# Scan stage: skip term and following states one slot later; attention: set-up weights on two queues, values by block pairs

## The edit

The skip term moves from slot 6 to slot 7, states 0 to 3 each one slot later (3 joins 4 in slot 10), and state 6 moves from slot 11 to slot 12, where 7 is; all others stay. In attention's set-up the loads of the second half of the weights are issued by ScalarE's queue, ahead of its constants, and those of the first half by SyncE's. The fill of two rows of KS[0] moves ahead of VectorE's wait for the weights. Values are made for block m of both halves in one product with 64 columns (13 products an image, each of two passes, instead of 25), and VectorE takes each bank in two copies, one for each half.

```diff
-    SKIP_AT = 6
+    SKIP_AT = 7
                 def states(n):
-                    return (0, 0, 0, 0, 0, 0, 1, 2, 3, 4, 5, 7, 8, 9, 10, 12)[n]
+                    return (0, 0, 0, 0, 0, 0, 0, 1, 2, 3, 5, 6, 8, 9, 10, 12)[n]
...
-    VCUT = 16
+    VCUT = 8
...
-        return out + [("V0", 1), ("V1", 1)]
+        return out + [("V0", 2), ("V1", 2)]
...
+        def load_half(queue, half):
+            cols = slice(64 * half, 64 * half + 64)
+            for dst, src in ((raw[0:64, 0, half, cols], d["L0_ffn_wq"]), (raw[64:96, 0, half, cols], d["L0_ffn_wk"]),
+                             (raw[0:64, 1, half, cols], d["wq_rotated"]), (raw[64:96, 1, half, cols], d["wk_rotated"]),
+                             (raw[0:32, 2, half, cols], d["L0_ffn_wv"]),
+                             (ln1[64 * half:64 * half + 64, :], d["L0_ffn_ln1_w"].rearrange("(c a) -> c a", a=1))):
+                queue.dma_start(dst, src).then_inc(weights_in, 16)
...
                 sp.wait_ge(su_dve, 1)
-                for half in range(2):
...
-                for h in range(NH):
-                    load(raw_o[:, 32 * h:32 * h + D], d["L0_ffn_wo"][:, D * h:D * h + D])
+                load_half(sp, 0)
+                for h in range(2):
+                    load_out(sp, h)
...
                 def values(t, where, i):
                     open_task(t, where)
-                    for n in range(VCUT * i, min(VCUT * i + VCUT, NB)):
-                        half, m = n // HALF, n % HALF
-                        o = (n - VCUT * i) * NKV * D
-                        mm = pe.matmul(MI[:, o:o + NKV * D], T[:, m, :], w_v[:, half, :], start=True, stop=True)
+                    for m in range(VCUT * i, min(VCUT * i + VCUT, HALF)):
+                        o = (m - VCUT * i) * 2 * NKV * D
+                        mm = pe.matmul(MI[:, o:o + 2 * NKV * D], T[:, m, :], w_v[:].rearrange("p h n -> p (h n)"),
+                                       start=True, stop=True)
                     mm.then_inc(mi_w, 1)
...
             @block.scalar
             def _(act):
                 act.dma_start(ident[:], d["ident"]).then_inc(weights_in, 16)
+                act.wait_ge(su_dve, 1)
+                load_half(act, 1)
+                for h in range(2, NH):
+                    load_out(act, h)
                 for dst, name in ((identb, "ident_bf16"), (mask_q, "mask_queries"), (den_sel, "sum_selector")):
                     act.dma_start(dst[:], d[name]).then_inc(consts_in, 16)
...
                 first_moment(1, 1)
+                dve.memset(KS[0][96:98], 1.0)
                 dve.wait_ge(su_pe, 1)
                 dve.wait_ge(weights_in, WEIGHTS)
...
-                def take_v(t, par, i):
+                def take_v(t, bank, par, i):
                     dve.wait_ge(mi_w, t.made)
-                    a, z = VCUT * i, min(VCUT * i + VCUT, NB)
-                    dve.tensor_copy(V[par][:, a:z, :, 0:D],
-                                    MI[:, 0:(z - a) * NKV * D].rearrange("p (n k e) -> p n k e", k=NKV, e=D)).then_inc(mi_r, 1)
+                    for half in range(2):
+                        a, z = VCUT * i, min(VCUT * i + VCUT, (HALF, NB - HALF)[half])
+                        both = bank[:, 0:(z - a) * 2 * NKV * D].rearrange("p (n a k e) -> p n a k e", a=2, k=NKV, e=D)
+                        dve.tensor_copy(V[par][:, half * HALF + a:half * HALF + z, :, 0:D], both[:, :, half]).then_inc(mi_r, 1)
...
-                dve.memset(KS[0][96:98], 1.0)
```

More of the change, by code:

```diff
@@ L1202, in image_tasks @@
                         if s == V0 + 2 * i:
-                            out.append((f"V{i}", 1))
+                            out.append((f"V{i}", 2))
                 if e == MTS[j] and not (last and j == NJ - 1):
@@ L1336, in stack_part, with load_out @@
                                     parts[half][KPART[a]][r:r + D, 0:n]).then_inc(done, 16)
+        def load_half(queue, half):
[5 more added lines that the diff above has]
+                queue.dma_start(dst, src).then_inc(weights_in, 16)
+        def load_out(queue, h):
+            queue.dma_start(raw_o[:, 32 * h:32 * h + D], d["L0_ffn_wo"][:, D * h:D * h + D]).then_inc(weights_in, 16)
         with nc.Block() as block:
@@ L1342, in _ @@
                     sp.dma_start(X0[:, a:z, :], h2r[a * P:z * P, :].rearrange("(n p) c -> p n c", p=P)).then_inc(half_in[h], 16)
-                def load(dst, src):
-                    sp.dma_start(dst, src).then_inc(weights_in, 16)
                 sp.wait_ge(su_dve, 1)
-                for half in range(2):
[L1348 to L1354, removed]
-                for h in range(NH):
-                    load(raw_o[:, 32 * h:32 * h + D], d["L0_ffn_wo"][:, D * h:D * h + D])
+                load_half(sp, 0)
+                for h in range(2):
+                    load_out(sp, h)
                 def load_x(b):
@@ L1451, in project_half, with value @@
                               T[rows].rearrange("p m t -> p (m t)")[:, c0:c0 + n], start=True, stop=True).then_inc(mi_w, 1)
-                def value(n):
-                    i = n // VCUT
+                def value(m):
+                    i = m // VCUT
                     t = Task("pro", 0, f"V{i}")
-                    if n % VCUT == 0:
+                    if m % VCUT == 0:
                         open_first(t)
-                    half, m = n // HALF, n % HALF
-                    o = (n - VCUT * i) * NKV * D
-                    mm = pe.matmul(pro_bank(t)[:, o:o + NKV * D], T[:, m, :], w_v[:, half, :], start=True, stop=True)
-                    if n % VCUT == VCUT - 1 or n == NB - 1:
+                    o = (m - VCUT * i) * 2 * NKV * D
+                    mm = pe.matmul(pro_bank(t)[:, o:o + 2 * NKV * D], T[:, m, :], w_v[:].rearrange("p h n -> p (h n)"),
+                                   start=True, stop=True)
+                    if m % VCUT == VCUT - 1 or m == HALF - 1:
                         mm.then_inc(mi_w, 1)
@@ L1631, in _ @@
                     tile(0, 0, j, n)
-                    if FIRST_V <= at < FIRST_V + NB:
+                    if FIRST_V <= at < FIRST_V + HALF:
                         value(at - FIRST_V)
@@ L1869, in image @@
                                     if s == V0 + 2 * i + 1:
-                                        take_v(Task(where, b, f"V{i}"), 1 - par, i)
+                                        take_v(Task(where, b, f"V{i}"), MI, 1 - par, i)
                             if e == MTS[j] + 1 and not (last and j == NJ - 1):
@@ L1926, in _ @@
                     if at == FIRST_V + VCUT:
-                        first_v(0)
-                    if at == FIRST_V + NB:
-                        first_v(1)
+                        take_v(Task("pro", 0, "V0"), pro_bank(Task("pro", 0, "V0")), 0, 0)
+                    if at == FIRST_V + HALF:
+                        take_v(Task("pro", 0, "V1"), pro_bank(Task("pro", 0, "V1")), 0, 1)
                     if at == FIRST_MT + 2:
```

## The computation

```python
# scan, for each of 128 channels d and 16 states n
h = exp(dt * A) * h + dt * B_t * u_t
y = einsum('bdn,bn->bd', h, C_t)           # sum over the 16 states
y = (y + D_param * xc) * silu(z)           # D_param * xc is the skip term
# attention: 8 images, 64 channels, 4 query heads, 2 key/value heads of 16
t = rmsnorm(layernorm(x)) * ln1_w
q, k, v = t @ wq.T, t @ wk.T, t @ wv.T     # q and k are then rotated (rope)
```

## Baseline

| | |
|---|---|
| time, median of 3 | 7006.05 us |
| profiled execution, its own time | 7014.46 us |
| its span | 7012.7 us |
| TensorE busy | 6299.5 us (90%) |
| VectorE busy | 5615.6 us (80%) |
| ScalarE busy | 4039.5 us (58%) |
| GpSimd busy | 3341.3 us (48%) |
| granted TensorE clock, mean | 0.967 |

### One profiled run, no edit

The page is one execution under the profiler, slowest core; times in us unless marked ns, Lnnn a source line. Parts: engine busy times, 40 slices in busy tenths (PEclk is TensorE's granted clock), DMA queues, the critical chain, the costliest instruction groups (busy, mean ns, idle before and its releaser), DMA issues. The chain is left out here.

```text
span 7012.7 us, 111965 instructions
## 1 busy us (share of the span) xinstructions
PE 6299.5 (90%) x31868; PEld 2781.5 (40%) x31868; DVE 5615.6 (80%) x8107; ACT 4039.5 (58%) x6177; POOL 3341.3 (48%) x3035
## 2 busy tenths in 40 slices
PE   7887888888888888888799999999999998999999
PEld 3333444444444444444333333333333333333333
DVE  3338999999999999999688887878888884666666
ACT  4446666666666666664166656665665665544444
POOL 2117888888888888888232221313222211111111
PEclk9999999999999999999699999999999999999999
DMA  6615555555555555555210101011010100000000
GB/s 110 89 38 188 203 203 198 201 198 200 199 202 199 199 199 201 198 201 174 49 26 10 25 10 24 18 21 24 11 25 9 24 5 18 19 19 18 18 18 14
DMA packets 383655, 667.32 MB, mean 95 GB/s; under 512 B 251746, under 2 KB 261674, under 8 KB 382858
## 3 DMA queue, kind: packets, MB, share of 16 engines
q1 hardware_dynamic: 375442, 642.85, 29.6%
q0 software_dynamic: 3840, 12.85, 1.2%
q10 hardware_dynamic: 3768, 4.56, 0.3%
HBM read 591.38 MB, written 38.85 MB: 90 GB/s over the span
## 5 line engine op out<-in xcount | busy, mean ns | idle before, releaser
L1699 ACT ACTIVATE at_E<-at_ST 128x512 f32<-128x512 f32 (+3 forms) x2944 | 1402.1, 551 | 923.5 <-PE at_ST L1531 919.9
L1032 POOL TENSOR_TENSOR mb_hc<-mb_hs,mb_cs 128x785 f32<-128x785 f32 x1024 | 1744.1, 1713 | 354.5 <-DVE mb_hs L967 343.7
L1830 DVE TENSOR_REDUCE at_pm<-at_MX 128x1 f32<-128x512 f32 (+2 forms) x2688 | 1621.9, 651 | 246.4 <-PE at_MX L1509 201.9
L729 PE MATMUL mb_PY<-mb_hc,mb_ident 128*128 128x512 f32 (+1 forms) x4096 | 1511.3, 498 | 0.0
L967 DVE TENSOR_TENSOR_SCAN mb_hs<-mb_dA,mb_carry,mb_PB 128x785 f32<-128x785 f32 x576 | 1065.5, 1850 | 90.6 <-DVE mb_PB L951 25.4
L1509 PE MATMUL at_MX<-at_KS,at_QS 96*128 96x512 bf16 (+2 forms) x2688 | 1028.0, 386 | 53.0 <-DVE at_pm L1830 43.1
L729 PEld LDWEIGHTS mb_PY<-mb_hc,mb_ident 128*128 128x128 f32 x4096 | 733.6, 191 | 621.4 <-issue 528.2
L1531 PE MATMUL at_ST<-at_QS,at_KS 98*128 98x512 bf16 (+3 forms) x3488 | 934.1, 333 | 16.9 <-ACT at_E L1699 8.8
L951 DVE TENSOR_TENSOR mb_PB<-mb_du,mb_PB 128x785 f32<-128x785 f32 x768 | 739.6, 963 | 68.4 <-PE mb_PB L716 56.3
L1552 PE MATMUL at_PO<-at_E,at_V 128*32 128x512 f32 (+3 forms) x6976 | 723.6, 501 | 20.3 <-ACT at_O L1706 16.0
L868 ACT ACTIVATE mb_dA<-mb_dt,mb_a_neg 128x785 f32<-128x785 f32 x768 | 697.4, 941 | 16.5 <-DVE mb_hs L967 11.3
(11 more groups left out here) (302 smaller groups left out, 8559.4 us busy)
## 6 DMA issues: line engine op xcount, KB each, us to landing
mb_cs<-scratch_bc_rows SPq DMA_DIRECT2D x512, 785.0 KB, 4.2
mb_bs<-scratch_bc_rows SPq DMA_DIRECT2D x256, 392.5 KB, 4.3
tok_img<-in_x_dram SPq DMA_DIRECT2D x16, 784.0 KB, 13.9
at_QS<-at_parts SPq DMA_DIRECT2D x192, 52.0 KB, 2.2
at_QS<-at_parts SPq DMA_DIRECT2D x192, 48.0 KB, 2.1
mo_x<-scratch_x SPq DMA_DIRECT2D x50, 128.0 KB, 2.4
mo_h<-scratch_h SPq DMA_DIRECT2D x50, 128.0 KB, 2.4
mb_G<-scratch_g_rows SPq DMA_DIRECT2D x32, 197.2 KB, 5.6
```

What stands on the lines that cost most here:

```text
L729: mm = pe.matmul(PY[:, lo:hi], ident[:], hc[n % KB][:, lo:hi], start=False, stop=n == S - 1, skip_group_check=True)
L1032: pool.tensor_tensor(hc[n % KB][:], hs[n % KB][:], cs[:, n % KB, :], ALU.mult).then_inc(hc_r, 1)
L1699: act.activation(E[(SOFF[j] + e) % 4][:, hh, a:z], ST[ring(par, 2 * (SOFF[j] + e) + hh, 2 * NSI)][:, a:z], ACT.Exp, scale=SC).then_inc(e_r, 1)
L1830: dve.tensor_reduce(pm[:, i % 4, h, c:c + 1], bank[:, 0:w], AX.X, ALU.max).then_inc(mx_r, 1)
```

## Measured

The kernel now needs 1.3% more time.

The changed kernel takes 7107.36 us (median of four, 7101.83 to 7112.92), the kernel before 7007.62 us beside it: a ratio of 1.0134, with a 95% interval of 1.0120 to 1.0147. It is 100 us slower where 25 us less were forecast.

What follows compares the result with a forecast made beforehand. The prediction gave each of three places its own limit: attention's set-up one chain behind the weights, values TensorE's passes, the scan VectorE's pace. Savings of 8 + 17 = 25 us, the scan nothing, took 7006 to 6981 us, range 6967 to 6994.

Steps and rivals of the forecast that it cites:

- the term for the scan: Scan: VectorE sets the pace, skip and state move within slack, most waits belong to unchanged steps; counted as nothing.
- The forecast's own way to a loss: Scan: skip and state 0 in one slot delay the next row 0.8 us in 64 units, about 7032 us; slower 0.05.
- Attention's set-up, 8 us: Attention's set-up: weights folded before tokens are ready, VectorE copies turned tokens 7.8 us earlier, the chain behind follows; 8 us.
- Values of the images made by block pairs, 17 us: Values of seven other images: 26 passes instead of 50 save 2.7 us an image, 19 us in all; counted as 17.

## Looking back

### Why the prediction was wrong

**The main cause, which the prediction did not have: an idle stretch on TensorE, and its clock.** The prediction held that moving the skip term and state 0 one slot later costs nothing, as they "move within slack". They had been filling the time in which TensorE waits for ScalarE ahead of the second subtraction. Without them TensorE stands idle there for 3.8 us a unit (222.8 us in 58 waits, before 30.6 us in 57), and the granted clock falls to 0.50 (1.2 GHz) within that stretch or just behind it. The skip term and state 0, now due just then, take 2.82 and 2.73 us in the unit shown instead of 1.59 and 1.48. The next row for VectorE comes late; VectorE's waits for rows grew from 25.0 to 105.2 us in 2600 us, and the scan from 2785.8 to 2891.8 us. It is not that TensorE stands idle for longer: over the scan that was 407.6 us before and 414.9 us after. The idle time is gathered in one place, and the same 8728 matmuls kept TensorE busy for 98.6 us more. With the scan's two edits taken back the kernel took 7005.93 us. With twelve spare products in the gap and the slots left as changed it took 7006.63 us, at a clock of 0.99 again. That second run settles the main part: the slots were as in the changed kernel, and 91 of the scan's 106 us came back.

The Trainium skill, "TensorE: Matmul & The Clock Gate", section "HAM oscillation — how this bites in real kernels", describes a kernel whose matmul clock is halved again in every pass of a loop, since each pass has a wait between two bursts of matmuls. This trace agrees: about 0.50 for some 6 us around a gap of 3.56 us, a fallen clock in all 64 units, and a mean of 0.91 over the scan.

**The step that failed** is the term for the scan, "I count nothing". The prediction gave as its reason that skip term and state move within slack, which asks whether the moved work fits in its new slot. At full clock it does: in the run with the gap filled the row of slot 8 followed the row of slot 7 by 2.98 us, with skip and state 0 between them. It did not ask what is left in the old slot. The term set at nothing measured 106 us.

**The forecast's own way to a loss** had the right sign, half the size and another reason. It priced skip and state 0 in one slot at 0.8 us a unit, a time of 7032 us, with no word on the clock. Measured was 1.66 us a unit, and with the gap filled, both still in one slot, at most 15 us of 106 were left.

**Attention's set-up, 8 us: right.** The weights' loads on two queues and the fill of key rows inside VectorE's wait were to let the turned tokens be copied earlier. They are copied 7.9 us earlier, and the stretch to the first product with V is 11.0 us shorter. With this part alone the kernel was faster by 0.26% (0.15 to 0.37), which is more than the 8 us; why it is more stays open.

**Values of the images made by block pairs, 17 us: the saving on TensorE was right, its way to the end was not.** 2.6 us an image went, 18.4 us of TensorE's time in all. But with the block pairs alone the kernel's ratio was 0.9993 (0.9985 to 1.0002). The prediction took it that what TensorE saves on the values shortens the images by nearly as much. The traces show the saving given back as idle time: 13.5 us more in waits for the DMA that stores the maxima of a group (the one looked at was held up by 6.3 us behind the stacking of the next image in SyncE's queue), and 10.1 us in two waits of about 5 us for nothing that the profile shows. The two waits are in four of the five traces with block pairs and in neither trace without. The fifth, of the kernel with the spare products, has the DMA's wait but not these two, and its images took 2383.0 us against 2399.9 to 2404.6 in the other four: there the saving arrives. So the two waits, with the somewhat lower clock (0.97 against 0.98), are what goes with the loss of this term, and the DMA's wait alone does not undo the gain. What the two waits are is left open, and no run was made to remove them alone.

Both attention parts together gained 6 us (ratio 0.9992, 0.9982 to 1.0001), less than the set-up alone (0.9974, 0.9963 to 0.9985). The intervals overlap a little, so whether block pairs cost something beside the set-up is not settled.

### What to carry to other kernels

Work that is moved out of a wait leaves a hole: before moving matmuls, look at what TensorE would do in their old place, and keep something there if another engine's answer is being awaited. Total idle time does not show this: nearly the same idle time (407.6 and 414.9 us), gathered in one place, went with a loss of 106 us here. Read the granted clock by stretch after each such move; more busy time for the same number of matmuls is its mark. A TensorE that is busy for 95% of a stage (1890.2 of 2000 us from 3600 to 5600 us before the change) does not promise that work taken off it shortens the stage: look for the waits that end next, on DMA queues too.

### What was new about the hardware

Twelve useless products a unit (2.94 us of TensorE in each of 63 units) made this kernel 100 us faster than it was without them, and as fast as it was before. The halved clock did not end when work came back: in the unit shown it was at 0.50 from within the second subtraction through a row, the skip term and state 0, which were dear for that reason, though TensorE was busy without a pause for the last 5 us of it. A lower clock does not cost the same everywhere: with the skip term alone moved back the scan's mean was 0.97 instead of 0.99, and its profiled scan took 2797.2 us against 2785.8 to 2793.6 in the four kernels whose scan is as before.
